# Writing the mask bias into the banks of the turned scores with VectorE instead of TensorE

### What is the reference?

```python
# layer 0
x = x + mha(x, x, sW..., mask0)            # stage 0
x = x + mha(x, ctx, cW..., mask1)          # stage 1
x = x + relu(x @ W1 + b1) @ W2 + b2        # stage 1, feed-forward
# layer 1
o = mha(x, ctx, W..., mask2) + x           # stage 2
x = layernorm(o) * gamma + beta
# in each mha
scores = q @ k.T / sqrt(16);  scores = where(blocked, -1e9, scores)
prob = softmax(scores);       out = (prob @ v) @ Wo
```

### What does the change do?

The matmul of an identity matrix with the turned mask bias, which opened each group of ps_t, is gone, and with it the identity in bf16. VectorE copies the bias into the bank instead, in slot k for slot k+3, behind the row maximum of slot k. The turned scores then add onto the bank, which TensorE has opened once at the start. The count of blocked keys, the second turn of the maxima (j = 1) and the projection of k move from ps_a to ps_o, the bank of the weighed values, with the waits that go with it. Some places in the table of slots move.

```diff
-    "pe_turn_ctx": 5, "act_take_ctx": 6,
-    "pe_project_out": ((9, 9), (7, 7), (7, 7)), "dve_residual": (10, 8), "dve_norm": 8,
+    "pe_turn_ctx": 5, "act_take_ctx": 5,
+    "pe_project_out": ((7, 7), (6, 6), (6, 6)), "dve_residual": (8, 7), "dve_norm": 7,
...
-    "act_take_k": 7, "act_part_k": 8, "pool_lo_k": 9,
+    "act_take_k": 6, "act_part_k": 7, "pool_lo_k": 8,
...
+def pair_at(slot):
+    return slot // 4 * 2 + slot % 2
...
 def count_blocked(a, d):
     reached(pe, bias_a_set, a, 1, 1)
-    reached(pe, v_out, a, 1, 1, back=1)
+    reached(pe, k_out, a, HALVES, HALVES, back=1)
+    if d.valid:
+        reached(pe, sums_out, d, BLOCKS, BLOCKS)
     for k in range(HALVES):
-        last = mm(ps_a[:, TOKENS:2 * TOKENS], ones[:], bias_a[:, k, :], ...)
+        last = mm(ps_o[:, TOKENS:2 * TOKENS], ones[:], bias_a[:, k, :], ...)
...
 def project_q(a, m):
-        reached(pe, some_set, a, 1, 1)
-        reached(pe, m_out, a, BLOCKS, BLOCKS, back=2)
+        reached(pe, v_out, a, 1, 1, back=1)
 def project_k(a, m):
-        reached(pe, q_out, a, HALVES, HALVES)
+        reached(pe, some_set, a, 1, 1)
+        reached(pe, m_out, a, BLOCKS, BLOCKS, back=2)
-    project(w[a.stage % 2]["k"], ...)
+    project(ps_o, w[a.stage % 2]["k"], ...)
 def project_v(a, m):
-        reached(pe, k_out, a, HALVES, HALVES)
+        reached(pe, q_out, a, HALVES, HALVES)
...
 def turn_max(c, j, a):
+    to = ps_o if j else ps_a
     if j == 0:
         reached(pe, v_out, c, 1, 1)
         if a.valid:
-            reached(pe, k_out, a, HALVES, HALVES)
+            reached(pe, q_out, a, HALVES, HALVES)
     else:
-        reached(pe, m_out, c, BLOCKS, 1)
+        if c.u_min >= 1:
+            reached(pe, sums_out, previous(c), BLOCKS, BLOCKS)
         if c.u_min + 1 < UNITS:
-            reached(pe, v_out, c, 1, 2)
+            reached(pe, k_out, c, HALVES, 2 * HALVES)
...
 def scores_less_max(c, slot):
     if not second(slot):
-        mm(ps_t[slot % 2][:], ident16[:], bias_c[c.p][:].rearrange("p t q -> p (t q)"), start=True, stop=False, ...)
+        reached(pe, bias_put, c, PAIRS, pair_at(slot) + 1)
...
 def weigh_values(c, j, ahead):
     if j == 0:
         reached(pe, v_out, c, 1, 1)
+        reached(pe, m_out, c, BLOCKS, BLOCKS)
+        if ahead.valid:
+            reached(pe, k_out, ahead, HALVES, HALVES)
...
+# TensorE, once before the steps
+for i in range(2):
+    for q in range(4):
+        last = mm(ps_t[i][:, q * P:(q + 1) * P], ones[:], ones[:], start=(q == 0), stop=True, ...)
+    last.then_inc(t_opened, 1)
...
+# VectorE
+def put_bias(c, slot):
+    reached(dve, handed, c, 1, 1)
+    if c.u_min == 0 and slot < 2:
+        dve.wait_ge(t_opened, slot + 1)
+    if slot < 2:
+        reached(dve, exp_done, c, HEADS, HEADS + slot - 1, back=1)
+    else:
+        reached(dve, exp_done, c, HEADS, slot - 1)
+    nc.vector.tensor_copy(ps_t[slot % 2][:], bias_c[c.p][:].rearrange("p t q -> p (t q)")).then_inc(bias_put, 1)
...
     if b.valid:
         row_max(b, k)
+    slot = (k + 3) % HEADS
+    of = c if k + 3 < HEADS else b
+    if of.valid and not second(slot):
+        put_bias(of, slot)
```

More of the change, by code:

```diff
@@ L47 @@
 AT = {
-    "pe_turn_sums": (3, 3), "dve_normalise": (3, 3), "pe_turn_ctx": 5, "act_take_ctx": 6,
-    "pe_project_out": ((9, 9), (7, 7), (7, 7)), "dve_residual": (10, 8), "dve_norm": 8, "pool_rstd": 9,
+    "pe_turn_sums": (3, 3), "dve_normalise": (3, 3), "pe_turn_ctx": 5, "act_take_ctx": 5,
+    "pe_project_out": ((7, 7), (6, 6), (6, 6)), "dve_residual": (8, 7), "dve_norm": 7, "pool_rstd": 9,
     "dve_norm_out": (11, 14, 15), "pe_hidden": (9, 10, 10, 11), "act_relu": (9, 10, 10, 11),
@@ L54 @@
     "pool_bias": 1, "pool_hand_over": 14, "pool_bias_t": 14, "pe_count": 3, "dve_some": 3,
-    "pe_q": (4, 4), "dve_take_q": 4, "act_part_q": 5, "pool_lo_q": 6, "pe_k": (5, 5), "act_take_k": 7, "act_part_k": 8, "pool_lo_k": 9,
+    "pe_q": (4, 4), "dve_take_q": 4, "act_part_q": 5, "pool_lo_q": 6, "pe_k": (5, 5), "act_take_k": 6, "act_part_k": 7, "pool_lo_k": 8,
     "act_k_first": (13, 4), "pe_v": (12, 13), "act_take_v": 1, "act_x_hi": 14, "pool_x_lo": 14,
@@ L216, in build @@
         bias = two("bias", [P, HALVES, TOKENS], BF16)
-        ident16 = sb("ident16", [P, P], BF16)
         bias_a = sb("bias_a", [P, HALVES, TOKENS], BF16)
@@ L265, in build @@
         w_hi, w_lo_first, w_lo_late, x_hi, x_lo = sem("w_hi"), sem("w_lo_first"), sem("w_lo_late"), sem("x_hi"), sem("x_lo")
-        const_set, ident_set, k_cols_set = sem("const_set"), sem("ident_set"), sem("k_cols_set")
+        const_set, k_cols_set = sem("const_set"), sem("k_cols_set")
         in_ready, mask_ready = sem2("in_ready"), sem2("mask_ready")
@@ L275, in build @@
         bias_set, bias_a_set, some_set, handed = sem("bias_set"), sem("bias_a_set"), sem("some_set"), sem("handed")
+        bias_put, t_opened = sem("bias_put"), sem("t_opened")
         q_out, k_out, v_out = sem("q_out"), sem("k_out"), sem("v_out")
@@ L405, in _, with count_blocked, project @@
             mm = nc.tensor.matmul
-            def count_blocked(a):
+            def count_blocked(a, d):
                 reached(pe, bias_a_set, a, 1, 1)
-                reached(pe, v_out, a, 1, 1, back=1)
+                reached(pe, k_out, a, HALVES, HALVES, back=1)
+                if d.valid:
+                    reached(pe, sums_out, d, BLOCKS, BLOCKS)
                 for k in range(HALVES):
-                    last = mm(ps_a[:, TOKENS:2 * TOKENS], ones[:], bias_a[:, k, :], start=(k == 0), stop=(k == HALVES - 1))
+                    last = mm(ps_o[:, TOKENS:2 * TOKENS], ones[:], bias_a[:, k, :], start=(k == 0), stop=(k == HALVES - 1))
                 last.then_inc(count_mm, 1)
             passes = [(k, left, right) for left, right in ((0, 0), (0, 1), (1, 0)) for k in range(HALVES)]
-            def project(stationary, moving, done, m):
+            def project(to, stationary, moving, done, m):
                 for i, (k, left, right) in enumerate(passes):
-                    last = mm(ps_a[:, m * TOKENS:(m + 1) * TOKENS], stationary[:, left, k, m * P:(m + 1) * P],
+                    last = mm(to[:, m * TOKENS:(m + 1) * TOKENS], stationary[:, left, k, m * P:(m + 1) * P],
                               moving[:, right, k, :], start=(i == 0), stop=(i == len(passes) - 1))
@@ L431, in project_q @@
                     reached(pe, x_lo, a, 2, 1)
-                    reached(pe, some_set, a, 1, 1)
-                    reached(pe, m_out, a, BLOCKS, BLOCKS, back=2)
-                project(w[a.stage % 2]["q"], xq_parts, q_mm, m)
+                    reached(pe, v_out, a, 1, 1, back=1)
+                project(ps_a, w[a.stage % 2]["q"], xq_parts, q_mm, m)
             def project_k(a, m):
@@ L439, in project_k @@
                     reached(pe, x_lo, a, 2, 2)
-                    reached(pe, q_out, a, HALVES, HALVES)
-                project(w[a.stage % 2]["k"], xkv_parts if a.stage else xq_parts, k_mm, m)
+                    reached(pe, some_set, a, 1, 1)
+                    reached(pe, m_out, a, BLOCKS, BLOCKS, back=2)
+                project(ps_o, w[a.stage % 2]["k"], xkv_parts if a.stage else xq_parts, k_mm, m)
             def project_v(a, m):
@@ L446, in project_v @@
                     weights_ready(a, "v")
-                    reached(pe, k_out, a, HALVES, HALVES)
+                    reached(pe, q_out, a, HALVES, HALVES)
                     reached(pe, m_out, a, BLOCKS, 1, back=1)
-                project(xkv_parts if a.stage else xq_parts, w[a.stage % 2]["v"], v_mm, m)
+                project(ps_a, xkv_parts if a.stage else xq_parts, w[a.stage % 2]["v"], v_mm, m)
             def scores(b, slot):
@@ L481, in turn_max @@
                 for q in range(HALVES):
-                    last = nc.tensor.transpose(ps_a[0:4 * BLOCK_PAIRS, q * P:(q + 1) * P],
+                    last = nc.tensor.transpose(to[0:4 * BLOCK_PAIRS, q * P:(q + 1) * P],
                                                mx_parts[:, q].bitcast(F32).rearrange("p h c r -> p (h c r)"), ident[:])
@@ L491, in scores_less_max @@
                         pe.wait_ge(signs_in, 16 * SIGNS)
-                        pe.wait_ge(ident_set, 1)
-                    reached(pe, handed, c, 1, 1)
                 if slot % BLOCK_SLOTS == 0:
@@ L499, in scores_less_max @@
                 if not second(slot):
-                    mm(ps_t[slot % 2][:], ident16[:], bias_c[c.p][:].rearrange("p t q -> p (t q)"), start=True, stop=False,
-                       skip_group_check=True)
+                    reached(pe, bias_put, c, PAIRS, pair_at(slot) + 1)
                 k_stack = (k_second if second(slot) else k_first)[j][c.p]
@@ L508, in scores_less_max, with weigh_values @@
                 last.then_inc(t_mm, 1)
-            def weigh_values(c, j):
+            def weigh_values(c, j, ahead):
                 reached(pe, exp_done, c, HEADS, BLOCK_SLOTS * (j + 1))
@@ L594, in step @@
                     if a.valid and k == AT["pe_count"]:
```

(20 more changed lines are left out.)

### What did one profiled run look like?

The page is one execution under the profiler, slowest core; times in us unless marked ns, Lnnn a source line. Parts: engine busy times, 40 slices in busy tenths (PEclk is TensorE's granted clock), DMA queues, the critical chain, the costliest instruction groups (busy, mean ns, idle before and its releaser), DMA issues.

```text
span 760.9 us, 16594 instructions
## 1 busy us (share of the span) xinstructions
PE 682.2 (90%) x5328; PEld 563.5 (74%) x5328; DVE 421.1 (55%) x1323; ACT 438.7 (58%) x859; POOL 261.2 (34%) x289
## 2 busy tenths in 40 slices
PE   3689999999999999999999999999998988988882
PEld 2567787877778788888888787878787776776652
DVE  2267666666666653535354535444446686676723
ACT  2347767677676755555455646454546666566450
POOL 4636425342344433131314131313133354352111
PEclk9999999999999999999999999999999999999998
DMA  3555545546555442323232323232324544434011
GB/s 108 97 114 138 140 104 113 113 142 181 128 138 126 103 120 57 93 56 91 55 91 56 113 56 114 57 112 58 112 57 125 135 118 107 131 72 99 16 30 41
DMA packets 83427, 74.52 MB, mean 98 GB/s; under 512 B 16048, under 2 KB 82480, under 8 KB 83360
## 3 DMA queue, kind: packets, MB, share of 16 engines
q1 hardware_dynamic: 79968, 68.19, 36.9%
q10 hardware_dynamic: 2272, 2.95, 1.2%
q0 software_dynamic: 1120, 2.53, 1.2%
HBM read 28.69 MB, written 6.29 MB: 46 GB/s over the span
## 4 chain that ended last, share of the span: by engine, by line
PE 69%; issue 10%; DVE 6%; ACT 6%; POOL 5%; DMA 3%; SPq 0%; ACTq 0%; POOLq 0%; DVEq 0%
PE ps_a L419 12%; PE ps_s L462 10%; PE ps_o L519 10%; PE ps_t L504 8%; PE ps_d L585 7%; PE ps_d L574 7%; PE ps_d L548 4%; PE ps_t L500 3%; PE ps_d L531 3%; DVE ps_s L679 2%; ACT probs L870 2%; DVE qf L661 2%; ACT v_c L863 2%; PE ps_d L555 1%; PE ps_a L482 1%
## 5 line engine op out<-in xcount | busy, mean ns | idle before, releaser
L870 ACT ACTIVATE probs<-ps_t 128x512 f32<-128x512 f32 x384 | 229.5, 600 | 207.7 <-PE ps_t L504 204.8
L679 DVE CUSTOM_DVE_ANT_0 ps_s<-ps_s,bias 128x256 f32<-128x256 f32 x384 | 155.8, 448 | 158.0 <-PE ps_s L462 156.1
L673 DVE TENSOR_REDUCE mx<-ps_s 128x2 f32<-128x512 f32 x192 | 132.2, 689 | 94.3 <-PE ps_s L462 93.2
L504 PE MATMUL ps_t<-q_stack,k_first 100*128 100x256 f32 x384 | 113.6, 378 | 0.0
L462 PE MATMUL ps_s<-k_second,q_stack 96*128 96x256 f32 x384 | 91.9, 321 | 15.0 <-DVE mx L679 14.7
L519 PE MATMUL ps_o<-probs,v_c 128*32 128x256 f32 x1536 | 93.4, 384 | 0.7 <-ACT probs L870 0.7
L462 PE MATMUL ps_s<-k_first,q_stack 96*128 96x256 f32 x384 | 86.2, 307 | 4.6 <-ACT k_first L843 3.8
L968 POOL TENSOR_TENSOR q_parts<-qf,q_parts 128x512 fp32r<-128x512 f32 x24 | 30.6, 1276 | 167.2 <-ACT q_parts L836 167.1
L462 PEld LDWEIGHTS ps_s<-k_second,q_stack 96*128 96x128 f32 x384 | 60.8, 192 | 26.6 <-DVE mx L679 24.5
L504 PEld LDWEIGHTS ps_t<-q_stack,k_first 100*128 100x128 f32 x384 | 75.9, 198 | 5.0
L504 PE MATMUL ps_t<-q_stack,k_second 100*128 100x256 f32 x384 | 79.0, 287 | 0.6 <-ACT probs L870 0.6
(11 more groups left out here) (109 smaller groups left out, 1064.9 us busy)
## 6 DMA issues: line engine op xcount, KB each, us to landing
q_stack<-q_parts SPq DMA_DIRECT2D x144, 128.0 KB, 3.2
k_second<-k_parts SPq DMA_DIRECT2D x144, 128.0 KB, 3.4
x_wait<-res SPq DMA_DIRECT2D x16, 256.0 KB, 2.8
xq<-x_wait SPq DMA_DIRECT2D x16, 256.0 KB, 3.0
xkv<-in_ctx SPq DMA_DIRECT2D x16, 256.0 KB, 3.9
res<-x_wait SPq DMA_DIRECT2D x16, 256.0 KB, 2.7
raw<-in_mask SPq DMA_DIRECT2D x16, 256.0 KB, 4.1
xq<-in_x SPq DMA_DIRECT2D x16, 128.0 KB, 3.0
```

What stands on the lines that cost most here:

```text
L504: last = mm(ps_t[slot % 2][:, k * TOKENS:(k + 1) * TOKENS], k_stack[0:MAX_ROWS, pair_of(slot), k * P:(k + 1) * P], q_stack[j][c.p][0:MAX_R ...
L673: nc.vector.tensor_reduce(mx[b.p][:, :, place[0], place[1], place[2]], ps_s[slot % 2][:].rearrange("p (t q) -> p t q", t=HALVES), AXIS.X, ...
L679: nc.vector.tensor_tensor_reduce(at, at, bias[b.p][:, q], 1.0, -HUGE, ALU.add, ALU.max, mx[b.p][:, q, place[0], place[1], place[2]:place[2 ...
L870: nc.scalar.activation(probs[:, block_of(slot), slot % BLOCK_SLOTS], ps_t[slot % 2][:], ACT.Exp, scale=SCALE).then_inc(exp_done, 1)
```

### How fast was the old version?

| | |
|---|---|
| time, median of 3 runs | 768.33 us (764.03 to 773.35) |
| profiled execution, its own time | 762.77 us |
| its span | 760.9 us |
| TensorE matmuls (PE) busy | 682.2 us, 90% |
| TensorE weight loads (PEld) busy | 563.5 us, 74% |
| VectorE (DVE) busy | 421.1 us, 55% |
| ScalarE (ACT) busy | 438.7 us, 58% |
| GpSimd (POOL) busy | 261.2 us, 34% |
| chain that ended last, share of PE / DVE / ACT | 69% / 6% / 6% |
| of it the bias matmul (L500) | 3% |

### What happened to the run time?

Change in run time: +10.7%.

The changed kernel took 847.86 us (median of 4 runs, 847.54 to 852.62) against 766.18 us before (median of 4): a ratio of 1.1075, 95% interval 1.0999 to 1.1151. That is slower by 82 us, where 783 us was predicted.

What follows compares the result with a forecast made beforehand. TensorE, busy 90% of the span, was taken to set the pace, coupled to VectorE through alternating score banks. From 768 us, 52 us saved (bias matmuls 42, count's wait 10) and 67 us of exposed copies added gave 783 us, range 735 to 808.

Steps and rivals of the forecast that it cites:

- the price of a copy that TensorE waits for: Turned scores on TensorE: each exposed VectorE copy costs 0.6 us, 67 us in all.
- TensorE's clock: TensorE over the whole span: the prediction has no term for a change of its clock.
- The direction and the mechanism of the waits: Copy stands behind its slot's row maximum, so next turned scores wait, 1.2 us late; slower by over 1%: chance 0.54.
- The count: Exposed copies: 6 in each of 16 units, 2 in each of 8 feed-forward units; the others hidden behind long TensorE work.
- The copy was estimated at 0.6 us: VectorE's 192 added copies of 128x512: 0.6 us each, from the 0.69 us maximum over 512 columns, 115 us in all.
- The gain of the moves: Count moved off the bank it shared with the copied v: its 10 us wait goes.
- the count's wait for v: The count of blocked keys waits 10 us for the copied v in a shared bank; predicted to go.
- The gain of the removed matmuls: TensorE: 192 bias matmuls removed at 0.22 us of issue each, 42 us saved.
- The strongest case for the other side: Copies fall into VectorE's 45% idle time, nearly the whole 52 us is kept, about 725 us; faster by over 1%: 0.33.

### Why was the prediction wrong?

The main cause of the slowdown is the place of the copy: it stands behind the row maximum in VectorE's ordered list, and TensorE's next turned scores wait for it. With the copy put ahead of the maximum and nothing else changed, the kernel took 734.43 us instead of 847.86, at the same VectorE busy time, and TensorE's waits for the copy fell from 97.3 to 10.8 us.

Two steps of the prediction failed: the price of a copy that TensorE waits for, and TensorE's clock, which it put at nothing without a reason.

- The direction and the mechanism of the waits were right. The prediction said that the copy would end 1.2 us after TensorE could have used it, for one pair of heads read from the trace of the kernel before. In a unit of the first stage the waits measured 1.1 to 1.3 us in the first of each two slots, and about 0.5 us in the second.
- The price was wrong. Having read 1.2 us, the sum priced each exposed copy at 0.6 us, its own length: 112 copies, 67 us. The count held, with 87 + 31 = 118 waits, but they took 0.95 us in the mean, and TensorE's idle time ahead of these matmuls was 112.5 us. The maximum ahead of the copy belongs to the wait as much as the copy: with the copy cut to 32 columns (0.195 us), waits of 54.6 us remained.
- The copy was estimated at 0.6 us and took 0.695 us (median) for 512 columns. With 32 columns it took 0.195 us, so 0.50 us / 480 = 1.04 ns per column and 0.16 us besides. The Trainium skill, "VectorE: DVE Perf Modes", sections "Specifications" and "Mode 1× (REGULAR) — the baseline", gives VectorE 0.96 GHz and one result per cycle in the mode that takes fp32 and PSUM operands; worked out from these figures, that is an estimate of 1.04 ns per column. These traces agree.
- TensorE's clock was left out altogether, and it is the second part of the loss. The granted clock fell from 0.992 to 0.903: at most 0.097 x 850.7 = 82 us in the changed kernel, against 0.008 x 760.9 = 6 us before. With matmuls of ones put into the waiting time the clock in the first stage's full units came back from 0.80 to 0.89 up to 1.00, and the kernel took 805.76 us, 42 us less, with more work. In five successive windows of the changed kernel, from 190 to 208 us, the clock was 1.00, 0.58, 0.99, 0.62 and 1.00. The Trainium skill, "TensorE: Matmul & The Clock Gate", section "A second HAM failure mode: psum-queue depth-cycling", tells of a kernel where frequent short idles between groups of matmuls make the clock swing between its two levels. These windows agree.
- The gain of the moves was too small, an error the other way, which hid part of the two above. The prediction took only the count's wait for v, 10 us. With the moves and the new slots, and the bias left to TensorE, the kernel took 721.95 us, 44 us less than before. In the feed-forward stage a unit went from 37.74 to 35.41 us with TensorE busy throughout: besides the count's wait, that of the output projection for the context (0.6 us in such a unit before) is gone. Which of the moved banks and slots brings how much was not tried.
- The gain of the removed matmuls was right where nothing waits: the feed-forward stage's unit took 33.7 us with the copy ahead of the maximum, 1.7 us less than the 35.41 us with the bias matmuls; the prediction's 0.22 us each gives 8 x 0.22 = 1.8 us.

The account, from the kernel with the moves alone (722 us): + 112 us of waits, + 82 - 16 = 66 us of clock (its own loss is 0.022 x 720), - 42 us of bias matmuls, gives 858 us against 848 measured. That it comes out 10 us too high fits the 82 us being an upper bound: where a low clock falls into a wait, it costs nothing.

The strongest case for the other side, 725 us with nearly all of 52 us kept, supposed that the copies fall into VectorE's idle time. The idle time was there: in the stretch at 206 us of the changed kernel VectorE stood idle for 2.39 us before a maximum, with the bank free. But an engine that works through its list in order cannot use it for a copy that is listed behind work it is waiting for. With the order turned the time came within 10 us of that case (734.43 us), which is in part luck: the moves brought 44 us, not 10. Against the moves alone the copy is no gain even in that order, 734.43 us to 721.95: what it wins in the feed-forward stage (1.7 us per unit) it loses in the last stage (2.9 us per unit).

### What carries over to other kernels?

Work that is moved to an engine with time to spare should be listed ahead of what that engine will wait for, where its own inputs are there early; a busy share says nothing of that. When pricing a new wait, take the whole stretch from the last event that both engines share to the release, not the length of the new instruction. Waits on TensorE are to be priced twice where they come often: as time, and as clock for the matmuls after them. When a change bundles several edits, run each alone: here the moves without the copy were the fastest kernel of all, 721.95 us.

### What did the runs show of the hardware?

In the changed kernel's full units of the first stage no wait for the copy was longer than 1.4 us, and yet TensorE's granted clock fell to about 0.6 for some 4 us at a time. Two 256-column matmuls that take 0.40 us together at 1.00 took 0.63 us then. The matmuls that bring the clock back need not do useful work: with ones times ones in the waits, six matmuls before a long one and two before a short one, the clock was 1.00 in full units.
